# Four output-projection tiles inside the last attention slots, and earlier measuring ahead of the FFN, in a fused two-layer kernel

## What was changed

- Scan: fourteen buffers for x in place of twelve, statistics seven tiles ahead in place of six, and the first block of the FFN measured from slot 27 in place of 29. The loads of w2 behind it begin two tiles sooner, and the first quantisation waits for the end of the scan's products.
- Start of the attention: the group scales of block 0 are made behind its four turns, not ahead of them.
- End of the attention: tiles 0 to 3 of the output projection are quantised and turned in slots 122 to 126, multiplied, normalised, added to x and turned again in slots 129 to 148 (the `head_*` functions), with two PSUM banks and buffers of the attention. The context tiles are measured sooner, the loads of x, of the biases and of the weights of the low-rank FFN are issued in the attention, and the weights in smaller parts with a semaphore each.
- Tail: it begins at slot -6; tiles 4 to 8 begin five slots apart (slots -6, -1, 4, 9, 14), tiles 9 on as before. The wait for the last context stores goes from the entry of the tail to the first output buffer's use.

```diff
--- before.py
+++ after.py
@@ -23,7 +23,7 @@
 MAGIC = 1536.0
 BIG = 1.0e30
 
-XR = 12
+XR = 14
 XT = 14
 
...
@@ -548,17 +552,17 @@
             s.ld_wsk[j], 16)
     E.dma_start(out=m.st_out[:], in_=d.w_out_t.rearrange("(c p) e -> p c e", p=128)).then_inc(
         s.ld_wout, 16)
-    for n in range(4, 12):
+    for n in range(4, 13):
         fetch(n)
     E.dma_start(out=m.cw[:], in_=d.conv_w[:]).then_inc(s.ld_conv, 16)
     E.dma_start(out=m.cb[:], in_=d.conv_b[:]).then_inc(s.ld_conv, 16)
     for n in range(NT + 4):
-        if n >= 4 and n + 8 < NT:
-            fetch(n + 8)
-        if n == 28:
+        if n >= 4 and n + 9 < NT:
+            fetch(n + 9)
+        if n == 26:
             for i in range(4):
                 E.wait_ge(s.xio[i], x_stored(i))
-                E.wait_ge(s.xio[8 + i], x_stored(20 + i))
+                E.wait_ge(s.xio[4 + i], x_stored(18 + i))
                 E.dma_start(out=m.cxs[i][:], in_=tiles(d.x1)[i]).then_inc(s.tile_io[i], 16)
         for c in scan_steps(n):
             if c == 0:
...
@@ -625,6 +629,8 @@
     norm(4)
     norm(5)
     for n in range(NT + 4):
+        if n + 6 < NT:
+            norm(n + 6)
         if n + 1 < NT and n % 4 == 3:
             project(n // 4 + 1)
         for c in scan_steps(n):
@@ -632,8 +638,6 @@
                 read_piece(E, m, s, W_SCAN, m.a_ring, m.a_scr, m.f_acc, m.f_rs, F_MEAN, c)
         if 1 <= n <= NT:
             rescale(n - 1)
-        if n + 6 < NT:
-            norm(n + 6)
         if 3 <= n < NT + 3:
             put(n - 3)
         if n + 1 < NT and n % 4 == 3:
@@ -720,13 +724,14 @@
     stats(4)
     project(0)
     stats(5)
+    stats(6)
     take(4)
     for n in range(NT + 4):
         if n == 14:
             mean_sums(E, s, W_SCAN, m.f_acc[0], 32, 1, 0)
             mean_close(E, s, own, m.psU[0], m.f_mwc[:, 0:1], m.f_rs[:, 0:1], 32, 1)
-        if n + 6 < NT:
-            stats(n + 6)
+        if n + 7 < NT:
+            stats(n + 7)
         if n + 5 < NT:
             take(n + 5)
         if n < NT:
@@ -736,8 +741,8 @@
         for c in scan_steps(n):
             if c >= W_SCAN.lag:
                 settle_piece(E, m, s, W_SCAN, m.a_ring, w1_piece(m), c - W_SCAN.lag)
-        if n >= 29:
-            for i in range(2 * n - 58, 2 * n - 56):
+        if n >= 27:
+            for i in range(2 * n - 54, 2 * n - 52):
                 measure_vector(E, m, s, own, i, 0)
 
...
@@ -1000,12 +1005,10 @@
             E.wait_ge(s.e_p, 1)
         E.dma_start(out=m.cxr[n % 2][:], in_=x_t[n]).then_inc(s.tile_io[4 + n % 2], 16)
 
-    for n in range(24, NT):
+    for n in range(22, NT):
         E.wait_ge(s.xio[n % XR], x_stored(n))
-        if n >= 26:
-            load_piece(E, m, s, W_FFN, m.w2_ring, w_src, n - 26)
-    for n in range(20, 24):
-        E.wait_ge(s.xio[n % XR], x_stored(n))
+        if 24 <= n < 30:
+            load_piece(E, m, s, W_FFN, m.w2_ring, w_src, n - 24)
     E.wait_ge(s.y_done, NT)
     for n in range(4):
         fetch(n + 4)
@@ -1073,6 +1076,7 @@
                      scale=m.csm[n // 4 % 2][:, 6, n % 4:n % 4 + 1]).then_inc(s.q_z, 1)
 
     E.wait_ge(s.ld_conv, 32)
+    E.wait_ge(s.y_mm, NT)
     for n in range(4):
         quantise(n)
     for k, i in SLOTS:
...
@@ -1293,10 +1297,10 @@
             E.memset(m.msk[:, 1], 1.0).then_inc(s.con_v, 1)
         if k == NW and 12 <= i < 30 and i % 2 == 0:
             quant_vector(E, m, s, own, 0, (i - 12) // 2)
-        if (k, i) == (NW + 1, 1):
-            attn_scales(E, m, s, 0)
         if k == NW + 1 and i in (2, 4, 6, 8):
             attn_take(E, m, s, i // 2 - 1)
+        if (k, i) == (NW + 1, 9):
+            attn_scales(E, m, s, 0)
         if i == 2 and 1 <= k <= NW:
             token_max(k - 1)
 
...
@@ -1629,8 +1633,10 @@
     if n < 0:
         return
     kind, no = BANKX_AT[n]
-    if kind == "turn":
+    if kind == "turn" and no < NT:
         E.wait_ge(s.q_take, NT + no + 1)
+    elif kind == "turn":
+        E.wait_ge(s.o_take, no - NT + 1)
     else:
         E.wait_ge(s.b_cx, no + 1)
 
...
+
+
+
+HEAD = 4
+HSLOT = 16 * NW + 1
+
+
+def head(u, d):
+
+    n, rest = divmod(u - HSLOT - d, 4)
+    return n if rest == 0 and 0 <= n < HEAD else None
+
+
+def head_measured(u):
+
+    for n in range(2 * HEAD):
+        if u == (16 * (NW - 1) + 4 + n if n < HEAD else 16 * (NW + 1) + n - HEAD):
+            return n
+    return None
+
+
+def head_quantise(E, m, s, n):
+    E.wait_ge(s.o_small, 1)
+    if n >= 2:
+        E.wait_ge(s.o_turn, n - 1)
+    else:
+        E.wait_ge(s.q_turn, 2 * NT)
+    E.activation(m.bzt[n % 2][:], m.ocs[n], AF.Identity, bias=m.cmagic[:],
+                 scale=m.osm[0][:, 6, n:n + 1]).then_inc(s.o_z, 1)
+
+
+def head_flip(E, m, s, n):
+    wait_bankx(E, s, ("turn", NT + n))
...
+    E.wait_ge(s.o_z, n + 1)
+    for c in range(8):
+        ins = E.transpose(m.bpsX[:, c, :], m.bzt[n % 2][:, 128 * c:128 * (c + 1)], m.idh[:])
+    ins.then_inc(s.o_turn, 1)
+
+
+def head_take(E, m, s, n):
+    if n == 0:
+        E.wait_ge(s.b_pp, 24 * (NW - 1))
+    E.tensor_scalar(m.bxqT[0][:, :, 128 * n:128 * (n + 1)], m.bpsX, -MAGIC, None,
+                    ALU.add)._wait_ge(s.o_turn, n + 1).then_inc(s.o_take, 1)
+
+
+def head_multiply(E, m, s, n, half):
+    if n == 0 and half == 0:
+        E.wait_ge(s.b_ev_v, 16 * NW)
+        E.wait_ge(s.b_ev_s, 16 * NW)
+        E.wait_ge(s.b_vev, 8 * NW)
+    if half == 0:
+        E.wait_ge(s.o_take, n + 1)
+        if n:
+            E.wait_ge(s.o_tl, n)
+    for c in range(8):
+        ins = E.matmul(m.psP[half], m.bxqT[0][:, c, 128 * n:128 * (n + 1)],
+                       m.tern["o"][:, c, 512 * half:512 * (half + 1)], start=(c == 0), stop=(c == 7))
+    ins.then_inc(s.o_mm, 1)
+
+
+def head_close(E, m, s, own, n, half):
+    ins = E.bn_stats(m.bbst[:, n, half, :], m.psP[half])._wait_ge(s.o_mm, 2 * n + half + 1)
+    if half:
+        ins.then_inc(*own.step())
+        E.bn_aggr(m.bmv[0][:, n, :], m.bbst[:, n])._wait_ge(*own.last()).then_inc(s.o_cl, 1)
+
+
+def head_close_small(E, m, s, own, n):
+    v, sm, cl = m.bsm[0], m.osm[0], m.bmv[0]
+    E.tensor_scalar(v[:, 2, n:n + 1], cl[:, n, 1:2], sm[:, 8, n:n + 1], 1e-5, ALU.mult, ALU.add)._wait_ge(
+        s.o_cl, n + 1).then_inc(*own.step())
+    E.tensor_tensor(v[:, 5, n:n + 1], v[:, 2, n:n + 1], m.expo[:, 0, 0:1], ALU.pow)._wait_ge(
+        *own.last()).then_inc(*own.step())
+    E.tensor_tensor(v[:, 3, n:n + 1], v[:, 5, n:n + 1], sm[:, 7, n:n + 1], ALU.mult)._wait_ge(
+        *own.last()).then_inc(*own.step())
+    E.tensor_scalar(v[:, 4, n:n + 1], cl[:, n, 0:1], -1.0, v[:, 3, n:n + 1], ALU.mult, ALU.mult)._wait_ge(
+        *own.last()).then_inc(s.o_pm, 1)
+
+
+def head_leave(E, m, s, n):
+    v = m.bsm[0]
+    if n:
+        E.wait_ge(s.o_x3, n)
+    E.activation(m.otl, m.psPP[:], AF.Identity, bias=v[:, 4, n:n + 1], scale=v[:, 3, n:n + 1])._wait_ge(
+        s.o_pm, n + 1).then_inc(s.o_tl, 1)
+
+
+def head_residual(E, m, s, n):
+    x = m.fxs[n]
+    E.wait_ge(s.xio[n], fx_loaded(n))
+    E.tensor_tensor(x[:], m.otl, x[:], ALU.add)._wait_ge(s.o_tl, n + 1).then_inc(s.o_x3, 1)
+
+
+def head_stats(E, m, s, own, n):
+    x = m.fxs[n]
+    E.bn_stats(m.bbst[:, n, 0, :], x[:, 0:512])._wait_ge(s.o_x3, n + 1)
+    E.bn_stats(m.bbst[:, n, 1, :], x[:, 512:1024]).then_inc(*own.step())
+    E.bn_aggr(m.bmv[1][:, n, :], m.bbst[:, n])._wait_ge(*own.last()).then_inc(s.x_aggr, 1)
+
+
+def head_small(E, m, s, own, n):
+    v, mv = m.bsm[0], m.bmv[1]
+    E.tensor_scalar(v[:, 6, n:n + 1], mv[:, n, 1:2], 1e-5, None, ALU.add)._wait_ge(
+        s.x_aggr, NT + n + 1).then_inc(*own.step())
+    E.tensor_tensor(v[:, 7, n:n + 1], v[:, 6, n:n + 1], m.expo[:, 0, 0:1], ALU.pow)._wait_ge(
+        *own.last()).then_inc(*own.step())
+    E.tensor_scalar(v[:, 8, n:n + 1], mv[:, n, 0:1], -1.0, v[:, 7, n:n + 1], ALU.mult, ALU.mult)._wait_ge(
+        *own.last()).then_inc(s.x_small, 1)
+
+
+def head_norm(E, m, s, n):
+    v = m.bsm[0]
+    if n >= 2:
+        E.wait_ge(s.x_turn, NT + n - 1)
+    E.activation(m.bzt[n % 2][:].bitcast(BF16), m.fxs[n][:], AF.Identity, bias=v[:, 8, n:n + 1],
+                 scale=v[:, 7, n:n + 1])._wait_ge(s.x_small, NT + n + 1).then_inc(s.x_norm, 1)
+
+
+def head_turn(E, m, s, n):
+    if n:
+        E.wait_ge(s.x_take, NT + n)
+    E.wait_ge(s.x_norm, NT + n + 1)
+    for c in range(8):
+        ins = E.transpose(m.hpsT[:, c, :], m.bzt[n % 2][:, 128 * c:128 * (c + 1)].bitcast(BF16), m.ident[:])
+    ins.then_inc(s.x_turn, 1)
+
+
+def head_accept(E, m, s, n):
+    E.tensor_copy(m.bxqT[1][:, :, 128 * n:128 * (n + 1)], m.hpsT)._wait_ge(
+        s.x_turn, NT + n + 1).then_inc(s.x_take, 1)
 
 
 def attn_group_scale(E, m, s, own, k):
@@ -1734,8 +1873,25 @@
             E.wait_ge(s.q_z, 2 * NT)
             for b in range(2):
                 E.wait_ge(s.c_out[b], 16 * 8)
-            for n in range(8):
+            for n in range(4):
                 tail_fetch_c(E, m, s, d, n)
+            for n in range(4):
```

(178 more changed lines are left out.)

114 lines of the change are left out of this document (47 added, 67 removed).

## The computation

```python
def layer0_scan(tokens, ...):             # on layernorm(x)
    x = tokens * rsqrt(mean(tokens**2) + 1e-4) * norm_w
    u = einsum('bsd,nd->bsn', x, W_in) + b_in
    state_t = sigmoid(log_decay) * state_(t-1) + u_t     # along the rows, 256 channels
    return tokens + states @ W_out.T + b_out + x @ W_skip.T + b_skip

def layer0_ffn(x, w1, conv_w, conv_b, w2):
    h = bit_linear(x, w1)                 # 1024 -> 4096, int8 rows, ternary weights
    h = silu(depthwise_conv1d(h, conv_w, conv_b))        # 3 taps along the rows
    return bit_linear(h, w2)              # 4096 -> 1024

def layer1_attn(x, wq, wk, wv, wo):       # rmsnorm, int8 rows, ternary weights in each bitlinear
    q, k, v = (bitlinear(x, w).reshape(B, S, 16, 64) for w in (wq, wk, wv))
    scores = einsum('bshd,bstd->bsht', q, k) / 8         # 16 heads of one token attend to each other
    ctx = einsum('bsht,bstd->bshd', softmax(scores), v)
    return bitlinear(swapaxes(ctx, 1, 2).reshape(B, S, D), wo)

def layer1_ffn(x, U1, V1, b1, U2, V2, b2):
    H = gelu((x @ U1) @ V1 + b1)          # 1024 -> 256 -> 4096
    return (H @ U2) @ V2 + b2             # 4096 -> 256 -> 1024

x = L0_attn_tokens                        # 16 x 2048 x 1024, float32
x = x + layernorm(layer0_scan(layernorm(x)))
x = x + layernorm(layer0_ffn(layernorm(x)))
x = x + layernorm(layer1_attn(layernorm(x)))
x = x + layernorm(layer1_ffn(layernorm(x)))
return x
```

## Where the time went without the edit

| what | value |
|---|---|
| time, median of 3 | 2413.11 us (2407.15 to 2417.1) |
| profiled execution, its own time | 2410.38 us |
| its span, slowest core | 2408.8 us (cores 2383.4 to 2408.8) |
| TensorE busy | 2068.4 us, 86% of the span |
| TensorE weight load | 993.6 us, 41% |
| VectorE | 1841.5 us, 76% |
| ScalarE | 1606.6 us, 67% |
| GpSimd | 1097.6 us, 46% |

### Its profile

The page is one execution under the profiler, slowest core; times in us unless marked ns, Lnnn a source line. Parts: engine busy times, 40 slices in busy tenths (PEclk is TensorE's granted clock), DMA queues, the critical chain, the costliest instruction groups (busy, mean ns, idle before and its releaser), DMA issues.

```text
span 2408.8 us, 37448 instructions; the slowest of 8 cores (2383.4 to 2408.8 us)
## 1 busy us (share of the span) xinstructions
PE 2068.4 (86%) x11460; PEld 993.6 (41%) x11460; DVE 1841.5 (76%) x3184; ACT 1606.6 (67%) x2462; POOL 1097.6 (46%) x1440
## 2 busy tenths in 40 slices
PE   4888756699999999999998599999996489999985
PEld 2333323244444444444443245555554134444432
DVE  6677858999999999999896658888877356666543
ACT  4676469565656565656795648777887267777664
POOL 3666720345656565656545621111100445666645
PEclk8998979799999999999999899999997699999997
DMA  9788678010112020201466545555464921222212
GB/s 294 248 283 278 218 268 291 30 53 36 70 36 70 36 71 35 79 27 54 144 206 218 210 88 124 114 112 108 75 154 90 192 93 66 105 106 99 78 45 88
DMA packets 155724, 300.50 MB, mean 125 GB/s; under 512 B 77534, under 2 KB 83678, under 8 KB 155532
## 3 DMA queue, kind: packets, MB, share of 16 engines
q1 hardware_dynamic: 144504, 276.07, 37.3%
q10 hardware_dynamic: 5044, 16.79, 1.7%
q0 software_dynamic: 5984, 5.24, 1.5%
HBM read 227.29 MB, written 75.50 MB: 126 GB/s over the span
## 4 chain that ended last, share of the span: by engine, by line
PE 43%; DVE 26%; POOL 9%; issue 7%; DMA 6%; ACT 6%; SPq 2%; POOLq 0%; DVEq 0%; ACTq 0%
PE c_psH L1324 11%; PE c_psO L1358 10%; PE b_psP L1881 5%; DVE c_cv L1180 3%; PE f_psH L2321 2%; PE f_psQ L2334 2%; DVE c_mnb L1194 2%; PE f_psO L2302 2%; PE b_psP L1889 2%; DVE c_w L496 2%; DVE c_mxb L1193 2%; DVE c_h2b L1216 1%; DVE c_cv L1182 1%; DVE b_sm L1530 1%; DVE b_mx L1814 1%
## 5 line engine op out<-in xcount | busy, mean ns | idle before, releaser
L1324 PE MATMUL c_psH<-c_xqT,c_w 128*128 128x512 bf16 x2048 | 501.4, 389 | 66.3 <-DVE c_cv L1182 65.1
L1324 PEld LDWEIGHTS c_psH<-c_xqT,c_w 128*128 128x128 fp8e4 x2048 | 198.3, 99 | 320.1 <-issue 109.7
L1081 ACT ACTIVATE c_cv<-c_psH,c_cw 128x512 f32<-128x512 f32 x256 | 175.2, 684 | 198.3 <-PE c_psH L1324 197.9
L1358 PE MATMUL c_psO<-c_w,c_h2b 128*128 128x512 fp8e4 x1024 | 243.3, 383 | 15.6 <-DVE c_h2b L1216 12.2
L1358 PE MATMUL c_psO<-c_w,c_h2a 128*128 128x512 fp8e4 x1024 | 244.3, 383 | 0.0
L1769 ACT ACTIVATE b_pr<-b_psS,b_nb,b_scl 128x128 bf16<-128x128 f32 x512 | 192.8, 468 | 66.0 <-DVE b_nb L1820 65.4
L1180 DVE SCALAR_TENSOR_TENSOR c_cv<-c_psH,c_cw,c_cv 128x510 f32<-128x510 f32 x256 | 188.9, 738 | 61.1 <-ACT c_cv L1081 60.2
L1881 PE MATMUL b_psP<-b_xqT,c_w 128*128 128x512 bf16 x1024 | 231.6, 379 | 3.3 <-DVE b_xqT L1666 1.8
L2134 ACT ACTIVATE f_hs<-f_psH,f_b 128x512 bf16<-128x512 f32 x256 | 168.1, 685 | 80.3 <-PE f_psH L2321 79.9
L1182 DVE SCALAR_TENSOR_TENSOR c_cv<-c_psH,c_cw,c_cv 128x510 f32<-128x510 f32 x256 | 191.6, 748 | 9.1
L1097 ACT ACTIVATE c_ur<-c_uf,cmagic 128x512 f16<-128x512 f32 x256 | 179.4, 711 | 25.2 <-DVE c_h2b L1216 11.9
(11 more groups left out here) (314 smaller groups left out, 4432.0 us busy)
## 6 DMA issues: line engine op xcount, KB each, us to landing
c_h2b<-c_w2t SPq DMA_DIRECT2D x58, 512.0 KB, 5.8
c_xs<-x SPq DMA_DIRECT2D x52, 512.0 KB, 4.3
c_xr<-x SPq DMA_DIRECT2D x32, 512.0 KB, 3.3
x<-c_xr SPq DMA_DIRECT2D x32, 512.0 KB, 2.6
c_h2a<-x SPq DMA_DIRECT2D x8, 2048.0 KB, 10.6
b_ctx<-b_cx SPq DMA_DIRECT2D x32, 512.0 KB, 3.9
c_h2a<-b_ctx SPq DMA_DIRECT2D x32, 512.0 KB, 4.4
a_xs<-x SPq DMA_DIRECT2D x24, 512.0 KB, 7.4
```

What stands on the lines that cost most here:

```text
L1081: E.activation(m.cv[i % 4][:], m.psH[i % 2][:], AF.Identity, scale=m.cw[:, 1, i:i + 1])._wait_ge(s.c_up, g + 1).then_inc(s.c_mid, 1)
L1324: ins = E.matmul(h[:], m.w1[:, c, 128 * i:128 * (i + 1)], m.cxqT[k % 2][:, c, :], start=(c == 0), stop=(c == 7))
L1358: ins = E.matmul(o[:, 512 * half:512 * (half + 1)], m.h2[k % 2][:, c, 128 * t:128 * (t + 1)], m.w2[:, c, 512 * half:512 * (half + 1)], sta ...
```

## Measured

Change in run time: -2.3%.

The kernel after takes 2356.43 us (median of 4 runs) against 2411.73 us before (median of 4): a ratio of 0.977 between undisturbed runs, with a 95% interval of 0.974 to 0.979, so about 55 us less.

A forecast was written before the change was run, and what follows sets the result against it. The prediction took a drained pipeline, not an engine's work, to bound the kernel where the change acts: 91 - 16 - 4 - 12 - 10 = 49 us less, plus 6 us perhaps partly kept, under 1 us for group scales; about 50, 2362 us, range 2340 to 2386.

The forecast's parts named there:

- the drained stretch: Between attention and first GELU output: some 91 us off the path, 12 us put back for the start of the tail.
- Tiles 4 and 5 inside the hidden products: Start of the FFN: both tiles, formerly finished before the first hidden product, now inside a nearly full TensorE, about 10 us more.
- Quantisations and turns under the projections: Attention with projections: four quantisations and turns on a full TensorE cost 4 us.
- The last attention stretch: End of the attention: leaves, norms and squares add 13.8 us to ScalarE, about 16 us at its fill.
- the prediction's way to the slower side: In the attention: in-order queues expose each head tile's chain, 64 us come back, time about 2425 us; slower had chance 0.04.
- The gap between scan and FFN: Between scan and FFN: measuring the first block two slots sooner should take 6 us off.
- weight rounding: Between scan and FFN: rounding on ScalarE and VectorE may keep an unsized part of the 6 us gain.

## Looking back

### Why the prediction was right, and which terms were off

The prediction said 2362 us; 2356.43 us was measured. The main cause is the one that it named: the drained stretch behind the attention. From the attention's last division to the first GELU output it takes 8.1 us in place of 85.7 (medians of the cores), 77.6 us less. The scan gave 16 us more, and the rest of the kernel took back 43, two thirds of it in the attention's last stretch.

**The drained stretch, forecast as 91 us gone and 12 put back: right.** The kernel before did the output projection of six tiles with all engines idle around them. The change does four of them under the attention's last slots and the next two under the first hidden products. The sum reckoned 79 us, and 77.6 were measured; both parts are smaller than forecast (85.7 gone, 8.1 left) and the errors cancel. It was fair to ask whether a single 14.31 us bias load, which the chain of waits showed at that place, was the whole matter. With only the wait for that load moved to its first use, in the kernel before, the stretch still took 73.8 us and the time went down by 0.7% (0.2 to 1.2%). So 12 us were the load's. The other 66, by the difference, were the serial work of the tiles and a wait of 4 us for the attention's last store at the entry; no run took the head tiles alone out of the change. The Trainium skill's page "Perfetto Trace Analysis", section "Optimization Strategy" (of identifying opportunities), says that where the busiest engine changes over time, interleaving those regimes may help. The traces agree: 77.6 us less in the drained stretch for 29.0 us more in the one that took the work in.

**Tiles 4 and 5 inside the hidden products, forecast as 10 us: right.** The first 32 hidden slots take 59.9 us in place of 49.7, 10.2 more, and nothing further is lost to the end of the kernel (10.3 more from the first to the last GELU output). TensorE was busy for 47.47 of 50 us there before and for 54.66 of 60 after, so about 7 of the 10 us are its own added work.

**Quantisations and turns under the projections, forecast as 4 us: right in size**, 3.1 were measured. The change also issues twelve loads of 512 KB in one go there in place of eight, and a store of v behind them took 16.9 us to land (8.2 before); how the 3.1 us divide between the two no run shows.

**The last attention stretch, forecast as 16 us longer: it was 29.** The step that failed is the price of the added work. The sum took ScalarE as the stretch's limit, added only ScalarE's new work and supposed that ScalarE would stay as full as before. The new work was counted right (13.8 us; 14.5 were measured). The other two steps were not.

- *The fuller engine.* VectorE was just as full before, 28.70 us in a window of 34, and the four head tiles brought it 17 us: statistics of the product, statistics of x, the copy of the turned tile, and the maxima of the next four context tiles. At VectorE's share before, 84%, its 45.75 us need 54 us, which is 20 more and not 16.
- *The fill.* The stretch took 63.1 us, some 9 more than that, because waits came with the tiles. (VectorE's share fell to 0.69 on the slowest core, where the stretch took 66 us.) There are three, and each partly covers the others. Two are the prediction's way to the slower side (each head tile's chain exposed by the queues, in which every engine works in program order, 16 us a tile) in a weak form: one path over TensorE's product and one over GpSimd's residual of 2.35 us and VectorE's statistics. With 7/8 of the products left out the stretch took 61.4 us, with the statistics moved behind the next maximum 63.7, with both 58.8. The third is a store of the attention's result that is issued behind the bias loads, the first of which took 7.70 us to issue: VectorE waits 0 to 4.9 us for it in the change, and 2.7 to 8.9 us once the other two waits are out. With the bias loads moved out, and nothing else, the stretch took 62.4 us, because the other two waits held it. With the first two out, the stretch less the wait for the store is 54.2 us on every core, which is the 54 us that VectorE's work needs at its old share. So about 4 of the missing 13 us are the fuller engine and about 9 are the waits. The 9 are worked out by subtraction; no run took out all three.

**The gap between scan and FFN, forecast as 6 us by measuring sooner: right sign, wrong cause, and the size was 16.** The gap itself shrank by half a microsecond: from the scan's last product to the first quantisation it is 16.3 us before and 15.8 after (medians). With the measuring put back to the late slots the first quantisation came at the same time, 287.8 against 288.4 us. What got shorter is the scan before it, which the prediction did not look at: its last product comes at 269.8 us in place of 285.2. It read the change's lines there (statistics seven tiles ahead, norms first in the slot, fourteen buffers) as what makes room for the measuring. In the scan of before TensorE waits 39.8 us for normalised tiles, and the DMA engines are 0.80 busy in its middle. With fourteen buffers alone the time was 0.2% shorter, with an interval that holds zero; with the new order alone 0.6%, and VectorE then waited 39.8 us for x tiles that had not landed; with both, 1.1% (0.976 to 1.002 for that ratio, 0.980 to 0.999 with the measuring too), and TensorE's wait fell to 3.0 us and VectorE's to 3.9. The intervals do not settle by how much the two together exceed their sum; the waits show that each takes away what the other leaves. A last product of a scan that was not changed moves by 4 us between two traces, so 14 or 15 us is as close as these runs size the gain.

The two misses have opposite signs, 10 us more gain and 13 us more cost, so that the total came out better than its terms: luck. The terms as listed add up to 55 us less (49, and 6 for the gap); the prediction took about 50, because weight rounding might keep a part of the 6. The medians of the times differ by 55 us and the profiled spans by 51.

### What to carry to other kernels

Between two stages look for the stretch where every engine is idle in turn, and move a few tiles of the next stage under the last slots of the one before: the gain is the whole serial latency of these tiles, and the cost is their work on whichever engine is fullest there. Add up every engine's new work against its own share in that window, not that of one engine alone, and look at what a load issued there stands in front of. If taking one wait out gains nothing, take out two before calling the stretch bound by work. When a change reorders a prologue to start a later step sooner, look at what the reorder does to the steady state first: buffers and order gave some 15 us here because each removed the wait that the other exposed.

### What the runs showed of the hardware

A wait that shows as the longest in the list need not be worth anything. VectorE's 9.4 us of waiting for GpSimd's residual went away with one edit, and its wait for TensorE's scores rose from 3.4 to 12.6 us (slowest core of each kernel). Stores of the attention's result landed in 3.9 us (median) in the last stretch before, with the DMA engines 0.40 busy, and in 6.9 us after, with 0.87; just ahead of that stretch one took 17.3 us behind twelve loads of 512 KB issued in one go. The load of the first bias, 16 KB, took 7.70 us to issue beside the weight loads, against 0.75 us in the kernel before; with it gone, the store that then came first in its queue took 7.10 us to issue in its place. The Trainium skill's page "DMA: Bandwidth & Descriptors", section "Issuing engines are not separate DMA queues", says that transfers of all issuing engines run on the same 16 DMA engines and interleave; these landing times agree with it. With only the bias loads gone the stretch was as long, 62.4 us against 63.1; with the two other waits out, the store's landing set its length from core to core, 56.8 to 63.1 us.
